# A graph attention layer with layer norm on eight cores: edge loads and prologue reordered, the end regrouped

### What does this kernel compute?

```python
def _L0_gnn_ref(h, adj, W, a):
    Wh = (h @ W.T).reshape(n, K, OUT_DIM).transpose(1, 0, 2)      # n = 8192, K = 4, OUT_DIM = 32
    score_src = jnp.einsum('knd,kd->kn', Wh, a1)[:, :, None]
    score_dst = jnp.einsum('knd,kd->kn', Wh, a2)[:, None, :]
    e = jax.nn.leaky_relu(score_src + score_dst, 0.2)
    e = jnp.where((adj == 0)[None, :, :], -jnp.inf, e)
    alpha = jnp.nan_to_num(_softmax(e), nan=0.0)
    h_prime = jnp.einsum('kij,kjd->kid', alpha, Wh)
    return h_prime.transpose(1, 0, 2).reshape(n, K * OUT_DIM)

x = _layernorm(x + _L0_gnn_ref(x, adj, W, a))                     # x: 8192 x 128, adj: 8192 x 8192 int32
```

### Which lines change?

The edge loads are issued after earlier steps. x is loaded and reduced in nine parts, the first of them a single quad ahead of the own rows. GpSimd does four tiles of step 0 before it issues the first edges. In the prologue the maxima, exponentials and the weighing of G come ahead of step 0's mask, and several of the row projections and copies stand elsewhere. In the last three steps (before: the last one) VectorE has no comparison tile. At the end each bank is closed as soon as its last product is in, ScalarE scales G's low sums, GpSimd takes no part, VectorE does the whole width, EPS is the bias of the square root, and the last rows are stored in two parts.

```diff
-    LOAD_AT = {2: 6, 3: 10, 4: 13, 5: 17, 6: 21, 7: 25}
+    LOAD_AT = {2: 5, 3: 8, 4: 12, 5: 15, 6: 19, 7: 23}
-    XCH = 8
+    X_CUTS = (0, 1) + tuple(range(2, QUADS + 1, 2))
+    XCH = len(X_CUTS) - 1
-    MEANWHILE = 5
-    POOL_EARLY = 6
+    MEANWHILE, MEANWHILE_2 = 1, 2
+    POOL_FIRST, POOL_EARLY = 4, 6
...
-        return 1 if LEAD <= k < STEPS - 1 else 0
+        return 1 if LEAD <= k < STEPS - 3 else 0
...
+            compare(0, tiles(0)[1][:POOL_FIRST])
+            pool.wait_ge(x_loaded[X_CUTS.index(QUADS // 2)], 16)
...
-            compare(0, tiles(0)[1]).then_inc(pool_compared, 1)
+            compare(0, tiles(0)[1][POOL_FIRST:]).then_inc(pool_compared, 1)
...
             # vector: prologue
-            take_step(0)
...
-            copy_rows(HEADS)
...
-            copy_rows(HEADS + 2)
-            take_rest(0)
...
             for m in range(units_before(0)):
                 weigh_G(m)
+            copy_rows(HEADS)
+            take_step(0)
+            copy_rows(HEADS + 2)
+            for m in range(units_before(0)):
+                leave_G(m)
+            take_rest(0)
...
             # scalar: the end
+            for b in range(G_BANKS):
+                act.wait_ge(acc_done, g * BANKS + b + 1)
+                at, n_G = b * PER_BANK, G_sums_in(b)
+                nc.scalar.activation(sum_G[:, at:at + n_G], sums_of(b)[:, 0:n_G, 1], ACT.Copy, scale=1.0 / LOW).then_inc(low_taken, 1)
...
-            nc.scalar.activation(rstd[:, g], mv[:, g, :, 1], ACT.Sqrt).then_inc(deviation_set, 1)
+            nc.scalar.activation(rstd[:, g], mv[:, g, :, 1], ACT.Sqrt, bias=eps_col[:, :]).then_inc(deviation_set, 1)
...
             # vector: the end
+            dve.wait_ge(dve_chain, link(nc.vector.tensor_tensor(sum_F[:, :, :], sum_F[:, :, :], per_sum(ratio_of(g), HC), ALU.mult)))
+            dve.wait_ge(dve_chain, link(nc.vector.tensor_tensor(sum_G[:, :, :], sum_G[:, :, :], sum_F[:, :, :], ALU.add)))
+            dve.wait_ge(dve_chain, link(nc.vector.tensor_scalar(rden[:, :], sum_G[:, :, D_OUT], TINY, None, ALU.max)))
+            dve.wait_ge(dve_chain, link(nc.vector.reciprocal(rden[:, :], rden[:, :])))
...
             # tensor: the end
+                        if closing and (col + BC == USED or first_sum + b * HEADS + h == 2 * SUMS - 1):
+                            close_bank(n)
```

More of the change, by code:

```diff
@@ L70, in act_tiles @@
             return FIRST_TILES[k]
-        return 9 - (k % 3 == 0) if k < QUADS else 8 - (k % 4 == 0) if k < STEPS - 1 else 8
+        return 9 - (k % 3 == 0) if k < QUADS else 8 - (k % 4 == 0) if k < STEPS - 3 else 8
     def dve_tiles(k):
-        return 1 if LEAD <= k < STEPS - 1 else 0
+        return 1 if LEAD <= k < STEPS - 3 else 0
     def units_before(q):
@@ L150, in gat_layernorm @@
         first = sb("first", [P, 1], fp32)
+        eps_col = sb("eps_col", [P, 1], fp32)
         psum = ctx.enter_context(nc.psum_tensor("psum", [P, 8 * 512], fp32))
@@ L158, in gat_layernorm @@
         pre = [psum[:, n * 1024:(n + 1) * 1024].rearrange("p (b c) -> p b c", c=PITCH) for n in range(PRE)]
-        row_bank = [bank(6), bank(7), bank(6), bank(7), bank(2), bank(3), bank(4), bank(0)]
-        own_bank = bank(1)
+        row_bank = [bank(6), bank(7), bank(6), bank(7), bank(2), bank(3), bank(1), bank(0)]
+        own_bank = bank(3)
         tops_row, top_wide = bank(BANKS)[0:HEADS + 1, 0:P], bank(BANKS)[:, 512 - HEADS - 1:512]
+        ident_wide = bank(BANKS)[0:HEADS + 1, 2 * P:2 * P + HEADS + 1]
         edge_bank = [bank(6), bank(7)]
@@ L230, in gat_layernorm @@
         shift_set = sem("shift_set")
-        far_chain = sem("far_chain")
-        far_sum_set = sem("far_sum_set")
+        low_taken = sem("low_taken")
+        first_y_set = sem("first_y_set")
         deviation_set = sem("deviation_set")
@@ L249, in sums_in, with G_sums_in, sums_of @@
             return min(PER_BANK, 2 * SUMS - b * PER_BANK)
+        def G_sums_in(b):
+            return max(0, min(b * PER_BANK + sums_in(b), SUMS) - b * PER_BANK)
+        def sums_of(b):
+            return acc[b][:, 0:sums_in(b) * BC].rearrange("p (k s c) -> p k s c", s=2, c=HC)
         def per_sum(v, width):
@@ L258, in rows_of, with x_part_cols @@
             return y[:, group_rows(g)].rearrange("p b (h c) -> p (b h) c", h=HEADS)
+        def x_part_cols(n):
+            return slice(X_CUTS[n] * QB * P, X_CUTS[n + 1] * QB * P)
         def group_rows(g):
@@ L291, in _ @@
             sync.dma_start(params_sb[:, 0:D_IN + 2 + D_ALL], params[:, :]).then_inc(params_loaded, 16)
-            load_own(0)
             for n in range(XCH):
-                cols = slice(n * N // XCH, (n + 1) * N // XCH)
+                cols = x_part_cols(n)
                 sync.dma_start(xT_sb[:, cols], xT[:, cols]).then_inc(x_loaded[n], 16)
+                if n == 0:
+                    load_own(0)
             for g in range(1, GROUPS):
@@ L298, in _, with store @@
             sync.dma_start(y[:, :, :], own_x[:, :, :]).then_inc(y_loaded, 16)
-            for g in range(GROUPS):
+            def store(rows):
+                sync.dma_start(out[:, rows], y[:, rows]).then_inc(stored, 16)
+            for g in range(GROUPS - 1):
                 sync.wait_ge(y_set[g], 1)
-                sync.dma_start(out[:, group_rows(g)], y[:, group_rows(g)]).then_inc(stored, 16)
-            sync.wait_ge(stored, 16 * GROUPS)
+                store(group_rows(g))
+            g, half = GROUPS - 1, IB // 2
+            sync.wait_ge(first_y_set, 1)
+            store(slice(g * IB, g * IB + half))
+            sync.wait_ge(y_set[g], 1)
+            store(slice(g * IB + half, (g + 1) * IB))
+            sync.wait_ge(stored, 16 * (GROUPS + 1))
         @block.gpsimd
@@ L307, in _ @@
             nc.gpsimd.memset(first[:, :], 0.0)
+            nc.gpsimd.memset(eps_col[:, :], EPS)
             nc.gpsimd.memset(a_blk[:, :], 0.0).then_inc(consts_set, 1)
@@ L385, in inverse_deviation @@
                 nc.gpsimd.tensor_scalar(shift[:, g], shift[:, g], -1.0, None, ALU.mult).then_inc(shift_set, 1)
-            pool.wait_ge(x_loaded[XCH // 2], 16)
+            compare(0, tiles(0)[1][:POOL_FIRST])
+            pool.wait_ge(x_loaded[X_CUTS.index(QUADS // 2)], 16)
             half = CHUNK // 2
@@ L427, in _ @@
             inverse_deviation(0)
[L429 to L441, removed]
         @block.scalar
@@ L502, in _ @@
             for t in range(QUADS):
-                if t < EARLY:
-                    copy_rows(2 * t + 1)
+                if 0 < t <= EARLY:
+                    copy_rows(2 * t - 1)
                 copy_wh(t)
-                if t > 0:
+                if t > 1:
                     lead(EARLY_TILES)
@@ L516, in _ @@
             nc.scalar.activation(exps[:, 1], exps[:, 1], ACT.Copy, scale=sigma[:, 0:1]).then_inc(exps_F_set, 1)
-            copy_rows(HEADS + 3)
+            lead(MEANWHILE_2)
             for m in range(units_before(0)):
@@ L521, in _ @@
                 first_F(m)
+            copy_rows(HEADS + 3)
+            lead(len(leading))
             act.wait_ge(ratio_arg_set, 1)
             nc.scalar.activation(ratio[:, :, :], s_own[:, :, :], ACT.Exp).then_inc(ratio_set, 1)
-            lead(len(leading))
             def normalise(g):
@@ L549, in _ @@
             normalise(0)
+            g = GROUPS - 1
+            for b in range(G_BANKS):
+                act.wait_ge(acc_done, g * BANKS + b + 1)
+                at, n_G = b * PER_BANK, G_sums_in(b)
+                nc.scalar.activation(sum_G[:, at:at + n_G], sums_of(b)[:, 0:n_G, 1], ACT.Copy, scale=1.0 / LOW).then_inc(low_taken, 1)
             nc.scalar.activation(first[:, :], first[:, :], ACT.Sqrt)
-            g = GROUPS - 1
             act.wait_ge(var_set, g + 1)
-            nc.scalar.activation(rstd[:, g], mv[:, g, :, 1], ACT.Sqrt).then_inc(deviation_set, 1)
+            nc.scalar.activation(rstd[:, g], mv[:, g, :, 1], ACT.Sqrt, bias=eps_col[:, :]).then_inc(deviation_set, 1)
         @block.vector
@@ L609, in _ @@
             for t in range(QUADS):
-                if t < EARLY:
-                    copy_rows(2 * t)
+                if 0 < t <= EARLY:
+                    copy_rows(2 * t - 2)
                 blk = slice(t * QB, (t + 1) * QB)
[L613 to L617, removed]
+                if t == QUADS - 1:
+                    dve.wait_ge(dve_chain, parts_taken)
+                    dve.wait_ge(dve_chain, link(nc.vector.tensor_reduce(x_top[:, 0:1], x_part[:, :], AX.X, ALU.max)))
+                    nc.vector.tensor_scalar(tops[:, HEADS:], x_top[:, 0:1], w_top[:, 1:2], 1.0, ALU.mult, ALU.max).then_inc(tops_set, 1)
                 dve.wait_ge(wh_psum, t + 1)
                 nc.vector.tensor_copy(d_steep[:, blk, :], pre[t % PRE][:, :, D_ALL:PC]).then_inc(d_set, 1)
+                if t in X_CUTS:
+                    n = X_CUTS.index(t)
+                    dve.wait_ge(x_loaded[n], 16)
```

(74 more changed lines are left out.)

### Where does the old version spend its time?

The page is one execution under the profiler, slowest core; times in us unless marked ns, Lnnn a source line. Parts: engine busy times, 40 slices in busy tenths (PEclk is TensorE's granted clock), DMA queues, the critical chain, the costliest instruction groups (busy, mean ns, idle before and its releaser), DMA issues.

```text
span 254.3 us, 10386 instructions; the slowest of 8 cores (246.3 to 254.3 us)
## 1 busy us (share of the span) xinstructions
PE 186.0 (73%) x4558; PEld 174.2 (68%) x4558; DVE 219.2 (86%) x239; ACT 193.8 (76%) x337; POOL 205.0 (81%) x306
## 2 busy tenths in 40 slices
PE   4999693997776099730895797789649768998910
PEld 4598443996766099730895797679649768998910
DVE  1376478999999998997799899999989959999995
ACT  2189858999989759998879999999999999304000
POOL 2059947999999959998993999999999999991040
PEclk9999977699999769995599999999959979999985
DMA  6999999400029700197079206922960980001001
GB/s 130 285 326 157 77 83 80 49 3 3 3 23 84 63 4 5 18 82 71 0 68 81 27 4 53 94 28 23 84 67 3 80 88 6 5 5 44 4 3 41
DMA packets 4126, 14.96 MB, mean 59 GB/s; under 512 B 368, under 2 KB 1520, under 8 KB 3184
## 3 DMA queue, kind: packets, MB, share of 16 engines
q0 software_dynamic: 2064, 8.39, 39.4%
q1 hardware_dynamic: 2016, 5.90, 8.0%
HBM read 38.93 MB, written 0.52 MB: 155 GB/s over the span
## 4 chain that ended last, share of the span: by engine, by line
DVE 25%; DMA 23%; issue 19%; PE 18%; POOL 8%; ACT 5%; SPq 1%; DVEq 0%; POOLq 0%; ACTq 0%
DMA edge<-adj 18%; PE psum L888 14%; DVE kept L597 8%; POOL kept L341 7%; DVE shared L606 5%; DMA shared<-xT 4%; DVE kept L592 3%; PE psum L827 2%; DVE G L679 2%; ACT kept L474 2%; DVE psum L672 2%; PE psum L802 1%; POOL F L355 1%; ACT F L486 1%; SPq L295 1%
## 5 line engine op out<-in xcount | busy, mean ns | idle before, releaser
L341 POOL TENSOR_SCALAR kept<-s_rows,d_steep 128x512 uint8<-128x512 f32 x226 | 152.2, 689 | 0.1
L474 ACT ACTIVATE kept<-s_rows,d_steep 128x512 uint8<-128x512 f32 x236 | 147.0, 713 | 0.4 <-PE psum L888 0.4
L888 PE MATMUL psum<-G,kept 128*128 128x66 f16 x2048 | 70.9, 196 | 16.8 <-issue 9.1
L888 PEld LDWEIGHTS psum<-G,kept 128*128 128x128 fp8e4 x2048 | 67.1, 99 | 18.0 <-issue 16.1
L597 DVE TENSOR_TENSOR kept<-psum,kept 128x2048 int32<-128x2048 int32 (+1 forms) x33 | 73.5, 2226 | 5.0 <-POOL kept L341 2.4
L888 PE MATMUL psum<-F,shared 128*128 128x66 f16 x2048 | 73.1, 198 | 3.1 <-issue 2.9
L606 DVE TENSOR_TENSOR shared<-kept,psum 128x2048 int32<-128x2048 int32 (+1 forms) x33 | 73.2, 2219 | 0.6
L888 PEld LDWEIGHTS psum<-F,shared 128*128 128x128 fp8e4 x2048 | 70.5, 101 | 3.6 <-issue 3.2
L827 PE MATMUL psum<-identb,edge 128*128 128x128 bf16 x256 | 21.8, 233 | 28.7 <-DMA edge<-adj 20.4
L827 PEld LDWEIGHTS psum<-identb,edge 128*128 128x128 bf16 x256 | 16.3, 105 | 30.3 <-DMA edge<-adj 18.6
L592 DVE SCALAR_TENSOR_TENSOR kept<-s_rows,d_steep,psum 128x512 uint8<-128x512 f32 x28 | 20.9, 745 | 8.2 <-PE psum L827 8.2
(11 more groups left out here) (98 smaller groups left out, 102.3 us busy)
## 6 DMA issues: line engine op xcount, KB each, us to landing
edge<-adj POOLq DMA_DIRECT2D x7, 1024.0 KB, 16.4
shared<-xT SPq DMA_DIRECT2D x8, 512.0 KB, 10.7
edge<-adj POOLq DMA_DIRECT2D x2, 512.0 KB, 19.2
own_xT_sb<-own_xT SPq DMA_DIRECT2D x2, 256.0 KB, 9.6
y<-own_x SPq DMA_DIRECT2D x1, 512.0 KB, 16.4
out<-y SPq DMA_DIRECT2D x2, 256.0 KB, 2.0
params_sb<-params SPq DMA_DIRECT2D x1, 129.0 KB, 2.8
```

Source lines behind the costliest of these rows:

```text
L341: last = nc.gpsimd.tensor_scalar(to, s, 1.0, dd, ALU.mult, ALU.add)
L474: last = nc.scalar.activation(to, s, ACT.Relu, bias=dd)
L888: last = nc.tensor.matmul(acc[n][:, col:col + BC], masks[:, h, u, b * P:(b + 1) * P, e], values[:, q * QB + u * E + e, h].rearrange("p s c ...
```

### How long did it take before?

| what | value |
|---|---|
| time, median of 2 runs | 257.76 us (257.42 to 258.11) |
| the profiled execution, its own time | 256.11 us |
| span of its slowest core (core 4) | 254.3 us |
| spans of the eight cores | 246.3 to 254.3 us |
| busy: PE, DVE, ACT, POOL | 186.0, 219.2, 193.8, 205.0 us |
| DVE busy of the stretches 44-105, 105-122, 122-153 us | 58.35 of 61, 13.62 of 17, 29.06 of 31 us |
| DVE busy of 153-169, 169-212, 212-241 us | 15.80 of 16, 38.31 of 43, 28.29 of 29 us |
| POOL busy of 44-105, 105-122, 122-153, 153-169, 169-212 us | 57.32, 16.06, 27.15, 15.95, 42.85 us |
| the end, after the last mask (241 us) | 13.3 us |

### Faster or slower?

The edit saved 3.3% of the run time.

The changed kernel takes 245.87 us (median of 11 runs, 244.64 to 246.68) against 257.6 us of the kernel before (median of 10, 252.54 to 260.89). The ratio is 0.9671, 95% interval 0.9625 to 0.9718: faster by 3.3%, or 8.4 us. It is less than the two medians give (11.7 us), since a ratio is taken over runs within 1.5% of a kernel's fastest and with no die slowed down, and of before only three of the ten are that (median 254.57 us).

The account below looks back on a forecast made before the run. VectorE, busy about 183 of 197 us, was taken to set the pace wherever the edges are there. Loads 5.5, prologue 1, tiles 1.4 and end 0.8, 0.6 and 0.4 made 9.7 us off 257.8; predicted 248.5 us, range 244.5 to 253.5.

Parts of the forecast that it names:

- late edge loads: Edge loads issued one to two steps sooner: nearly all of VectorE's 8.2 us of waits for edges go; 5.5 us off.
- the prologue, put at 1 us: Start: exponentials about 5 us sooner, but VectorE does the same work before step 1; about 1 us reaches the end.
- GpSimd's wait of 5.5 us for the exponentials: Prologue: GpSimd loses this 5.5 us wait because the exponentials come about 5 us sooner.
- The last steps' tiles: Last steps: VectorE drops its comparison tile in two more of them, 0.74 us each; 1.4 us off.
- The end: After the last products: ScalarE's scalings 0.8 us, the whole-width chain 0.6 us, no EPS addition and smaller last store 0.4 us.
- ScalarE's scalings: End: ScalarE takes three scalings, the first 0.40 us, off VectorE; 0.8 us off.
- the chain of arithmetic: End, 244.87 to 248.68 us: whole width on VectorE without GpSimd, estimated at 3.2 us; 0.6 us off.
- the rest: End: no addition of EPS and a smaller last store; 0.4 us off.
- The rival: GpSimd is the true limit or blocks on earlier loads; only prologue and end count, 254 us; within 2% given 0.16.

### Why was the prediction right, and where it missed?

The prediction was 248.5 us, with a range of 244.5 to 253.5 us; 245.87 us was measured. Its terms add up to 9.7 us off 257.8 us, which is 248.1 us.

**The main cause: late edge loads.** It was said that VectorE sets the pace and waits for edges because GpSimd issues each load only a few steps before its rows are needed, and that loading sooner is worth 5.5 us. That mechanism holds. With only the load steps changed in the kernel before, the time fell from 257.19 to 251.9 us, by 5.3 us. With only the load steps put back in the changed kernel it rose from 245.87 to 253.52 us over all runs, by 7.7 us, and to 251.25 us over the four shortest, by 5.4 us. TensorE's waits for edges went from 13.7 to 20.4 us per core to at most 0.3 us. It is the largest part of the gain. The size was drawn from VectorE's 8.2 us of waits, all put down to the loads. Only 3.7 us of them stand right behind a load; the other 4.5 us follow pauses of TensorE in the middle of its products, which by the order of events in the traces are late instruction packets. The estimate came out near because loading sooner also keeps those pauses from VectorE, which the prediction did not say. With only the load steps changed, TensorE's pauses hardly shrank (those over 0.6 us, between 44 and 225 us: 9.9 to 8.9 us, mean of the eight cores), but VectorE's waits that follow them fell from 1.8 to 0.5 us, and those behind loads from 2.1 us to 0. In the changed kernel 1.0 us is left on the mean core and 3.6 us on the slowest.

**The step that missed: the prologue, put at 1 us.** It was argued that VectorE does the same work before step 1, so only 1 us is left. With the old prologue in the changed kernel it took 248.4 us against 245.87 to 246.35 us, which is 2.1 to 2.5 us. What was overlooked is a wait, not work: before, VectorE's order put step 0's mask ahead of the spreading of the maxima, and it stood 1.7 us there (up to 3.3 us on another core) until the first edges had come and been transposed. With the old prologue still in place it was 1.0 us on a core that took 241.2 us, and 3.6 us on one that took 246.4 us. With the exponentials first, VectorE comes to that mask at 35 us and does not wait, and it starts step 1's mask at 44.3 us where it was 46.6 us with the old prologue (means of the eight cores). No run put back this order alone, but the wait that it avoids, 2.5 us on the mean core with the old prologue, is of the size of the whole difference. GpSimd's wait of 5.5 us for the exponentials also went, as said, to 0.2 us.

**The last steps' tiles, put at 1.4 us:** VectorE has no comparison tile in two more of the last steps. With the two tiles put back the time was 1.0 us longer over all runs, within their scatter, and 1.4 us longer on the fastest core of every run.

**The end, put at 1.8 us** (0.8 for ScalarE's scalings, 0.6 for the chain of arithmetic, 0.4 for the rest): it is 1.8 us in the trace, as 1.1, 0.4 and 0.3 us; with the old end put back the kernel took 1.0 to 1.5 us more. The operations over the whole width take 0.71 us each for 528 elements and 0.69 us for 512. The halves of 256 elements took 0.67 to 0.79 us each while GpSimd worked on the other half, and 0.42 us once it had finished, and the chain took 3.4 us where 3.2 us was estimated. The Trainium skill, page "VectorE: DVE Perf Modes", section "The TRN2 errata — SBUF-src ops pay a fixed extra latency per instruction", puts an fp32 tensor_tensor of N elements at (N+151)/0.96 ns; by that, an estimate, it is 707 ns for 528 and 424 ns for 256 elements, and the trace agrees with 0.71 and 0.42 us.

**The rival,** that GpSimd is the true limit or blocks on the earlier load, and the time stays at 254 us. Both halves of it occur, and both are small: GpSimd stands 1.62 us and 1.11 us at two loads on the slowest core until the old chunk has been transposed, and VectorE's waits for GpSimd's tiles rose from 2.4 to 3.3 us. Before, GpSimd was done with its last tiles by 228.1 us and the last mask ended at 241.2 us; it had slack to give.

**Why it came out lower than the sum.** The prologue gave 1.1 to 1.5 us more than it was credited with. How much the loads gave beyond their 5.5 us depends on the runs that are counted: 2.2 us over all, nothing over the shortest. The ratio (0.9671, 8.4 us) lies below the 9.7 us of the sum and the difference of the medians (11.7 us) above it, and the runs don't settle which is nearer. That the sum came near is in part luck: the prologue was put too low, and 4.5 of the 8.2 us from which the loads were sized were waits of another kind.

### What carries over to other kernels?

A load that a worker engine issues between its tiles should be placed by when its buffer comes free, not by when the data are needed: here a shift by one to two steps, one line, took 5 of 257 us off by itself, and the spread of the cores went from 9.2 to 5.4 us. In a start-up, put the work that waits for data from outside behind the chain that doesn't: here VectorE's wait for the first edges was handed on to all that stood behind it. And read what a wait costs on the engine that sets the pace, core by core: 20.4 us of waiting for edges on TensorE were 5.4 us on VectorE, 1.7 us of them at the start. In a total of a tile's waits, see first whether products and weight loads are counted together, as they were in the 39.0 us here.

### What did the runs show of the hardware?

TensorE pauses in the middle of a run of 64 products that need nothing new. In the changed kernel the pause sits ahead of the same product of the same step on several cores, with quite different lengths: ahead of the last 56 products of an F pass it is 0.42 us on core 1, 1.70 us on core 0 and 3.84 us on core 2, and 4.44 us on core 1 of another execution. The granted clock is 0.81 on core 2 both from 164 to 166 us, where TensorE has no pause, and in the window of the pause:

```profile
168.00:172.50 4.50, 0.66 (x17) 0.54 (x15) 4.47 (x3) 4.50 (x9) 4.41 (x7) 0.81 0.83 82
```

(Columns: us; busy of PE, PEld, DVE, ACT, POOL; granted clock; DMA share; GB/s.) By the order of events, what ends these pauses is an instruction packet that comes late. The page lists an instruction queue, q8, with 36 packets of 16 KB:

```profile
q8 instruction: 36, 0.59, 1.0%
```

That is one for about every 127 of TensorE's 4,560 products and as many weight loads, and nearly all the long pauses sit a multiple of about 128 products apart. The kept traces have the time of each packet. In us from the start of the core's span:

| kernel, core | TensorE stands | the packet runs | it resumes after the packet |
|---|---|---|---|
| changed, core 2 | 168.51 to 172.34 | 169.84 to 171.10 | 1.24 |
| changed, core 2 | 190.74 to 194.46 | 192.01 to 193.11 | 1.35 |
| changed, core 0 | 169.48 to 171.19 | 168.84 to 169.79 | 1.40 |
| changed, core 1 | 192.59 to 195.50 | 193.19 to 194.12 | 1.38 |
| before, core 4 | 183.09 to 187.67 | 185.37 to 186.33 | 1.34 |
| before, core 4 | 201.91 to 205.91 | 203.54 to 204.62 | 1.29 |

After 44 us the eight profiles, of eight cores each, have 138 pauses of 2 us or more at "issue", and each of them ends 1.03 to 1.62 us after such a packet. On core 1, where the pause ahead of the 56 products is 0.42 us, the packet had ended at 166.91 us, 1.42 us before they start. A packet is late while an edge load fills the DMA engines: in the changed kernel, over eight cores and from 44 to 235 us, 48 packets ran with the load taking over 90% of the engines' time, and 13 of them ended a pause over 2 us; 156 ran with the load taking under 10%, and the longest pause at these was 0.43 us. So the 3.6 us that VectorE still waits on the slowest core go back to an edge load again, by way of TensorE's instructions and not of the edges.

The Trainium skill, page "Runtime: NRT & Kernel Launch", section "Instruction fetch mechanics", says that an engine's instructions are refilled in 16 KiB blocks by its own DMA queue while the current ones run, at a cost that is mostly hidden. The packet size agrees; the cost is not hidden here when a load is under way. This is read from the order of events in the traces. No run changed the load's packets or the number of TensorE's instructions, and that would be the next thing to try.
